# Logarithms, running sums, exponentials and coefficients of a recurrence: all heads at once, or head by head

## The chip, the cores and the metric

The kernel runs on one core of a Trainium2 chip. The metric is device time in microseconds, the median of several runs. A profiled execution is one more run, with its own time. Engines go by the profile's names: PE is TensorE (matmul), PEld its weight load, DVE is VectorE, ACT ScalarE, POOL GpSimd, SP SyncE. "L723" is line 723 of the kernel before.

## What is computed

One layer: layer norm, a projection, a short causal convolution, a second-order recurrence over 2048 positions for 4 heads with 128 states, an output projection, then a second layer norm and a mixture of 8 experts with a shared one. The part that matters here is the recurrence (x is 2048 x 128, `dt` is one number per position and head):

```python
dt = jnp.clip(jax.nn.softplus(dt_raw + dt_bias), DT_MIN, DT_MAX)
theta = THETA_BOUND * jax.nn.sigmoid(theta_raw)
A = theta * theta
kdamp = K_MAX * jax.nn.sigmoid(k_raw)
...
denom = 1.0 + dt_t[:, :, None] * kdamp + dt_t[:, :, None] ** 2 * A
v = (v - dt4 * A[None, :, None, :] * y + dt4 * u_t[..., None] * Bv_t[:, :, None, :]) / denom[:, :, None, :]
y = y + dt4 * v + dt4 * u_t[..., None] * By_t[:, :, None, :]
o = jnp.einsum('bhpn,bhn->bhp', y, Cy_t) + jnp.einsum('bhpn,bhn->bhp', v, Cv_t)
```

## The kernel before

The 2048 positions are 16 tiles of 128, and 4 tiles are a group (`NG` = 4 groups, `GT` = 4 tiles). The states lie on the 128 partitions. Running products of `denom` inside half tiles (`MID` = 64 positions) take the division out of the recurrence; they come as sums of logarithms. `KP` = 16 is the number of pairs (tile, head) of a group.

The front of a group makes its coefficients, in steps numbered by `F_...`:

- `xn`, transposed by TensorE; logits of `dt`; softplus; `dt` clipped; one row per pair.
- `F_BCAST` + h, h = 0 to 3: TensorE copies the rows of head h to all partitions (`HB`); ACT makes `den_of(h)` (L709, `avec`*dt + `kvec`) and copies dt into `ab` (L711); DVE multiplies the two (L965, 512 columns). Into `lden` comes dt*(kdamp + dt*A).
- `F_LOG`: one logarithm over all 2048 columns of `lden` (L716, bias 1).
- `F_SCAN`: two running sums of 1024 columns each (L972), backward for the first halves and forward for the second. `keep` is 0 where a half begins and so cuts the sum there.
- `inverse_den` (L723) and `running_den` (L726): two exponentials of 2048 columns into `de`.
- `beta` (L978): one product of 2048 columns, `de` x dt. `alpha` (L986): four instructions of 512, one per head, over the dt in `ab`. Its last one raises `ab_done`.
- `matrices` (DVE L1032 to L1057 and POOL L1373 to L1376), behind `ab_done`: the 2 x 2 step matrices. Then 32 steps of two DVE instructions (L1003) run the recurrence of all pairs of the group; the rest of the positions is filled in (L1082).

Then comes the pair loop of the group, `for k in range(MID_STEPS)` with 24 steps. Its pairs q run at k = 0 to 15: TensorE projects (L518), ACT squares (L773), DVE makes products (L1100, L1118, L1120), POOL makes `wt` (called `big` in the rows, L1362) and `vt` (L1365), TensorE multiplies (L540), DVE masks (`gtm`, L1108). Tiles end behind it: state to the next tile (`zz` L1128, `x` L1138 and L1139, `xi` L1142), `gate` on POOL (L1398), `y` on DVE (L1150), output projection, residual on DVE (L1156). The front of group g + 1 is laid into this loop by step numbers: denominators at k = 10 to 13, logarithm at ACT's k = 14, scans at k = 15 and 16, exponentials at k = 18 and 19, `beta` at k = 19, `alpha` at k = 20. Behind the loop come the second norm (`rstd` on POOL L1333, `xn` on DVE L932), the matrices of the next group between its parts, and the experts, whose matmuls run beside the next group's steps.

Each engine has one instruction queue in program order and waits on counting semaphores: `den_done`, `ln_den`, `lcum` (scans), `inv_den` and `de_done` (exponentials), `beta_done`, `ab_done`. For group 0 the front runs alone, ahead of everything else; the loop's step numbers order it too, but nothing stands between them.

ACT holds one table of functions at a time. Where the next function isn't in it, a load stands ahead of it (ACT_TABLE_LOAD in the rows).

## Time and profile before

| | |
|---|---|
| median of 2 runs | 580.72 us (580.05 to 581.39) |
| the profiled execution: time / span | 585.86 us / 584.1 us |
| mean granted TensorE clock | 0.893 of full |
| DVE busy | 483.9 us, 83% |
| PE / PEld busy | 440.9 / 349.7 us, 75% / 60% |
| ACT / POOL busy | 269.0 / 208.7 us, 46% / 36% |
| first step (L1003) of groups 0 to 3 at | 51.90, 172.51, 305.62, 436.50 us |

The span is what the profile's instructions cover, and the execution's own time has 1.76 us more around it. Durations below come from this one execution. The distance from one group's first step to the next is what a group costs.

### The profile page before, as it was taken

The numbers are of one execution on the slowest core, as the hardware profiler recorded it, in microseconds if no ns is written. First come the engines' busy times: TensorE is split into PE (matmuls) and PEld (weight loads), VectorE is DVE, ScalarE is ACT, GpSimd is POOL, SyncE is SP. The second block draws the span as 40 slices with busy tenths as digits, with TensorE's granted clock in tenths as the row PEclk, the third lists the DMA queues.
The fourth block names the chain that finished last, engine by engine and source line by source line (L and its number), as shares of the span: only waits on it lengthen the run. The fifth ranks groups of instructions, "written<-read, shape, count | busy, mean of one in ns | idle before, by whom it ended". The sixth has DMA issues, their size and how long they took to land.

```text
span 584.1 us, 9224 instructions
## 1 busy us (share of the span) xinstructions
PE 440.9 (75%) x3204; PEld 349.7 (60%) x3204; DVE 483.9 (83%) x1192; ACT 269.0 (46%) x435; POOL 208.7 (36%) x268
## 2 busy tenths in 40 slices
PE   2942007997979928897989928897989928996997
PEld 1832006885756727685857717785856717774675
DVE  5389998989799998879799998979799997784332
ACT  1641233555665524455646624455656624332532
POOL 2030006667610017547620007657620017774000
PEclk9968557999999959899979968999989959999799
DMA  7400000000000010000000000000000000000000
GB/s 231 121 1 1 0 0 1 3 2 2 0 1 0 2 36 2 1 1 1 2 1 1 2 18 1 2 2 0 1 2 0 2 18 2 2 2 1 1 0 19
DMA packets 8416, 7.04 MB, mean 12 GB/s; under 512 B 1578, under 2 KB 7603, under 8 KB 8243
## 3 DMA queue, kind: packets, MB, share of 16 engines
q1 hardware_dynamic: 8370, 6.46, 3.7%
q8 instruction: 26, 0.43, 0.3%
q14 instruction: 20, 0.16, 0.1%
HBM read 5.41 MB, written 1.05 MB: 11 GB/s over the span
## 4 chain that ended last, share of the span: by engine, by line
PE 25%; DVE 24%; POOL 10%; issue 8%; ACT 3%; POOLq 0%; DVEq 0%; ACTq 0%
PE HB L485 7%; DVE tp L1003 3%; DVE xr L1216 3%; POOL vt L1365 3%; PE OO L499 3%; PE RR L499 3%; POOL big L1362 2%; DVE mm L1120 2%; DVE mm L1082 2%; DVE hist L1003 2%; POOL rinv L1382 2%; DVE pr L1082 2%; PE BC L518 2%; PE HB L450 1%; DVE xn L932 1%
## 5 line engine op out<-in xcount | busy, mean ns | idle before, releaser
L1362 POOL TENSOR_TENSOR big<-mm 128x256 f32<-128x256 f32 x64 | 48.7, 762 | 262.8 <-DVE mm L1120 262.8
L518 PE MATMUL BC<-xnT,winT 128*128 128x128 f32 x512 | 76.0, 295 | 79.0 <-DVE mm L1120 78.8
L518 PEld LDWEIGHTS BC<-xnT,winT 128*128 128x128 f32 x512 | 67.6, 206 | 84.8 <-DVE mm L1120 81.3
L485 PE MATMUL HB<-xnT,w 128*128 128x512 f32 x144 | 74.8, 650 | 2.2 <-ACT gtm L837 1.2
L1365 POOL TENSOR_TENSOR vt<-mm 128x256 f32<-128x256 f32 x64 | 58.8, 919 | 0.0
L757 ACT ACTIVATE pr<-hist 128x512 f32<-128x512 f32 x32 | 34.0, 1112 | 51.5 <-DVE hist L1003 51.3
L779 ACT ACTIVATE big<-GV 128x256 f32<-128x256 f32 x64 | 24.5, 383 | 67.8 <-PE GV L542 66.8
L540 PE MATMUL GV<-big,vt 128*128 128x128 f32 x256 | 44.8, 301 | 11.7 <-POOL vt L1365 11.7
L1003 DVE TENSOR_TENSOR tp<-big,hist 128x256 f32<-128x256 f32 x124 | 51.9, 418 | 1.4
L1118 DVE TENSOR_TENSOR mm<-BC,pr 128x512 f32<-128x512 f32 x64 | 44.0, 688 | 5.0 <-POOL vt L1365 0.2
L540 PEld LDWEIGHTS GV<-big,vt 128*128 128x128 f32 x256 | 36.2, 204 | 18.2 <-POOL vt L1365 15.7
L1120 DVE TENSOR_TENSOR mm<-BC,pr 128x512 f32<-128x512 f32 x64 | 43.5, 680 | 0.0
L485 PEld LDWEIGHTS HB<-xnT,w 128*128 128x128 f32 x144 | 26.5, 206 | 27.9 <-issue 13.8
L499 PEld LDWEIGHTS RR<-w,gtm 128*128 128x128 f32 x288 | 35.1, 192 | 9.7 <-issue 6.7
L499 PEld LDWEIGHTS OO<-w,sqs 128*128 128x128 f32 x288 | 35.3, 192 | 8.4 <-issue 7.7
L773 ACT ACTIVATE hist<-BC 128x512 f32<-128x512 f32 x38 | 22.4, 595 | 35.3 <-PE BC L518 35.1
L1003 DVE TENSOR_TENSOR hist<-tp 128x128 f32<-128x128 f32 x128 | 36.4, 285 | 1.8
L499 PE MATMUL RR<-w,gtm 128*128 128x128 f32 x288 | 36.8, 278 | 0.8 <-ACT sqs L837 0.8
L499 PE MATMUL OO<-w,sqs 128*128 128x128 f32 x288 | 36.6, 277 | 0.0
L837 ACT ACTIVATE sqs<-HB,b 128x512 f32<-128x512 f32 x36 | 24.5, 687 | 21.7 <-PE HB L485 21.6
L837 ACT ACTIVATE gtm<-HB,b 128x512 f32<-128x512 f32 x36 | 24.4, 686 | 18.8 <-PE HB L485 18.8
L450 PE MATMUL HB<-xnT,taps 128*128 128x256 f32 x128 | 32.9, 414 | 0.0
(172 smaller groups left out, 1014.9 us busy)
## 6 DMA issues: line engine op xcount, KB each, us to landing
xr<-in_x SPq DMA_DIRECT2D x4, 256.0 KB, 4.9
winT<-in_w_inT SPq DMA_DIRECT2D x1, 1024.0 KB, 6.5
w<-in_rw SPq DMA_DIRECT2D x1, 1024.0 KB
out<-xr SPq DMA_DIRECT2D x4, 256.0 KB, 2.3
taps<-in_dw_wT SPq DMA_DIRECT2D x1, 512.0 KB, 3.7
w<-in_sw SPq DMA_DIRECT2D x2, 128.0 KB
winT<-in_w_inT SPq DMA_DIRECT2D x1, 130.0 KB, 2.6
winT<-in_w_inT SPq DMA_DIRECT2D x1, 128.0 KB, 3.3
```

What stands on the lines that cost most here:

```text
L450: last = pe.matmul(hb[:, j * 2 * TS:(j + 1) * 2 * TS], taps[:, k, j * 128:(j + 1) * 128], xt[:, o + k:o + k + 2 * TS], start=(k == 0), sto ...
L485: pe.matmul(hb[:], w1[:, e, i * 128:(i + 1) * 128], xnT2[:], start=True, stop=True)\
L499: last = pe.matmul(yb[:, c * TS:(c + 1) * TS], h[:, i, c * TS:(c + 1) * TS], w2[:, e, i, :], start=(i == 0), stop=(i == 1 and e != NE))
L518: last = pe.matmul(b[:, j * TS:(j + 1) * TS], winT[:, col:col + NS], xt, start=True, stop=True)
L540: pe.matmul(b[:, G_COLS], v[:, i, :], w[:, i, :], start=(i == 0), stop=(i == 1))
L757: last = act.activation(view(pr, slot, (SL, 4 * KP), (2 if f else -2, CHUNK)), view(hist, n * CHUNK % RING * ST + f * 4 * KP, (1, 4 * KP), ...
L837: act.activation(hh[n % 2][:, i, :], hb[:], ACT.Gelu, bias=b1[:, e, i:i + 1]).then_inc(h_free, 1)
L1003: dve.tensor_tensor(*args).then_inc(step, 1)
L1118: dve.tensor_tensor(m[:, 0:2], view(y, TS, (TS, 2), (0, 2), (1, TS)), view(pr, o + 1, (-1, 2), (SL, 2), (1, TS)), ALU.mult)
L1120: dve.tensor_tensor(m[:, 2:4], view(y, 0, (3 * TS, 2), (0, 2), (1, TS)), view(pr, W0 + o + 1, (0, 2), (SL, 2), (1, TS)), ALU.mult).then_in ...
L1362: pool.tensor_tensor(wt[q % 8][:], m[:, 0], m[:, 3], ALU.add)
L1365: pool.tensor_tensor(vt[q % 2][:], view(m, 5 * TS, (-3 * TS, 2), (1, TS)), view(m, 3 * TS, (TS, 2), (1, TS)), ALU.subtract).then_inc(wv_do ...
```

## The change

The work from the logarithm on is cut by head. `lden` is laid out by head, so that a head's 4 tiles lie together (256 columns for each direction).

- The logarithm becomes four of 512 columns, at ACT's steps `F_LOG` + h = 11 to 14, head h behind `den_done` of head h.
- The two scans of 1024 become eight of 256, two per head, at DVE's steps k = 13 to 16. In group 0 they stand between the denominators: the scans of a head follow the denominator of the next.
- The two exponentials of 2048 become eight of 512 (`powers`), inverse and plain of a head behind each other, all at ACT's k = 18.
- `beta` of 2048 becomes four of 512, and `coefficients` takes beta and alpha of a head behind each other, all at k = 19. Alpha of a head waits for its own beta.
- ACT is told to load the table `natural_log_exp_and_others`, at the start and at `F_EXP` of each later group. It holds both functions, so that the loads ahead of the logarithm and ahead of the first exponential go.

Not shown: `keep` has 256 columns in place of 1024.

```diff
@@ -75,10 +75,10 @@
 P_FIRST = (KP + 1, KP + 2)
-F_INV, F_BETA, F_DEN, F_ALPHA = KP + 2, KP + 3, KP + 3, KP + 4
-
-(F_STATS, F_XN, F_XNT, F_LOGITS, F_EXP, F_LOG1P, F_ROWS, F_BCAST, F_LOG, F_SCAN, F_CENTRE) = (
-    1, 2, 3, 5, 6, 7, 8, 9, 13, 15, 17)
+F_INV, F_COEF = KP + 2, KP + 3
+
+(F_STATS, F_XN, F_XNT, F_LOGITS, F_EXP, F_LOG1P, F_ROWS, F_BCAST, F_LOG, F_SCAN) = (
+    1, 2, 3, 5, 6, 7, 8, 9, 11, 13)
 def due(g, k, lag):
@@ -280,9 +280,10 @@
             if what == 3:
                 fill_op(row(f, 1 - f, 1), row(f, 1 - f, 0), tmp(f), ALU.add)
-        den_of = lambda h: view(lden, h * MID, (NH * MID, GT), (KP * MID, 2), (1, MID))
-        powers = lambda o: view(de, o, (MID + 1, 2), (SL, KP), (1, MID))
-        logs = lden[:].rearrange("p (f k t) -> p f k t", f=2, k=KP)
+        HC = GT * MID
+        den_of = lambda h: view(lden, h * HC, (MID, GT), (NH * HC, 2), (1, MID))
+        logs_of = lambda h: view(lden, h * HC, (NH * HC, 2), (MID, GT), (1, MID))
+        powers_of = lambda o, h: view(de, o + h * SL, (MID + 1, 2), (NH * SL, GT), (1, MID))
         block = ctx.enter_context(nc.Block())
         LN1, LN2 = 0, 1
@@ -694,6 +695,8 @@
                     hb = h_read("logits", g)
                     act.activation(lraw, hb[:, 0:KP], ACT.Copy).then_inc(h_free, 1)
                 if k == F_EXP:
+                    if g:
+                        act.preload_act_table_set("natural_log_exp_and_others")
                     act.wait_ge(dt_e, g + 1)
                     act.activation(le, lx, ACT.Exp).then_inc(dt_exp, 1)
                 if k == F_ROWS:
@@ -704,26 +707,26 @@
                     hb = h_read("bcast", g, h)
                     if h == 0 and g:
-                        act.wait_ge(de_done, g)
+                        act.wait_ge(de_done, NH * g)
                         act.wait_ge(fill, FILL_OPS * g)
                     act.activation(den_of(h), hb[:].rearrange("p (c f t) -> p c f t", c=GT, f=2), ACT.Identity,
                                    bias=kvec[:, h:h + 1], scale=avec[:, h:h + 1])
                     act.activation(view(ab, DTN + h * SL, (NH * SL, GT), (1, TS)), by_tile(hb[:]), ACT.Copy)\
                         .then_inc(h_free, 1)
-                if k == F_LOG:
-
-                    act.wait_ge(den_done, NH * (g + 1))
-                    act.activation(lden[:], lden[:], ACT.Ln, bias=1.0).then_inc(ln_den, 1)
-
-            def inverse_den(g):
-                act.wait_ge(lcum, 2 * (g + 1))
+                if 0 <= k - F_LOG < NH:
+
+                    h = k - F_LOG
+                    act.wait_ge(den_done, NH * g + h + 1)
+                    act.activation(logs_of(h), logs_of(h), ACT.Ln, bias=1.0).then_inc(ln_den, 1)
+
+            def powers(g):
                 if g:
                     act.wait_ge(wv_done, KP * g)
-                act.activation(powers(PC), logs, ACT.Exp, scale=-1.0).then_inc(inv_den, 1)
-
-            def running_den(g):
-                act.activation(powers(0), logs, ACT.Exp).then_inc(de_done, 1)
+                for h in range(NH):
+                    act.wait_ge(lcum, NH * g + h + 1)
+                    act.activation(powers_of(PC, h), logs_of(h), ACT.Exp, scale=-1.0).then_inc(inv_den, 1)
+                    act.activation(powers_of(0, h), logs_of(h), ACT.Exp).then_inc(de_done, 1)
             def front_late(g, what, i):
                 hb = h_read(what, g, i)
@@ -837,14 +840,14 @@
                     act.activation(hh[n % 2][:, i, :], hb[:], ACT.Gelu, bias=b1[:, e, i:i + 1]).then_inc(h_free, 1)
+            act.preload_act_table_set("natural_log_exp_and_others")
             act.wait_ge(ld_s, LD_S)
             act.activation(sgt[:, 2 * NH:4 * NH], sgt[:, 0:2 * NH], ACT.Exp, scale=-1.0).then_inc(prep_a, 1)
             act.wait_ge(cst_g, 1)
             act.wait_ge(prep, 1)
             for k in range(MID_STEPS):
                 front_early(0, k)
-            inverse_den(0)
-            running_den(0)
+            powers(0)
             act.wait_ge(ld_w, LD_W)
             for i in range(2):
@@ -873,9 +876,7 @@
                                 front_late(g + 1, what, 0)
                     if g + 1 < NG:
                         if k == F_INV:
-                            inverse_den(g + 1)
-                        if k == F_DEN:
-                            running_den(g + 1)
+                            powers(g + 1)
                 if g + 1 < NG:
                     front_late(g + 1, "u", 1)
                     front_late(g + 1, "z", 1)
@@ -959,30 +960,32 @@
                         dve.wait_ge(ub_done, GT * (g - 1))
                     dve.tensor_scalar(dtts[g % 2][:], lp[0], DT_MIN, DT_MAX, ALU.max, ALU.min).then_inc(dt_done, 1)
                 if 1 <= k - F_BCAST < 1 + NH:
-
-                    h = k - F_BCAST - 1
-                    dve.wait_ge(h_free, h_read_of("bcast", g, h))
-                    dve.tensor_tensor(den_of(h), den_of(h), view(ab, DTN + h * SL, (NH * SL, GT), (MID, 2), (1, MID)),
-                                      ALU.mult).then_inc(den_done, 1)
-                if 0 <= k - F_SCAN < F_CENTRE - F_SCAN:
-
-                    dve.wait_ge(ln_den, g + 1)
-                    f = k - F_SCAN
-                    run = view(lden, KP * MID if f else KP * MID - 1, (1 if f else -1, KP * MID))
-                    dve.tensor_tensor_scan(run, keep[:], run, 0.0, ALU.mult, ALU.add if f else ALU.subtract)\
-                        .then_inc(lcum, 1)
-
-            def beta(g):
-
-                dve.wait_ge(inv_den, g + 1)
-                dve.tensor_tensor(view(ab, PC + 1, (SL, KP), (1, TS)), view(de, PC + 1, (SL, KP), (1, TS)),
-                                  view(ab, DTN, (SL, KP), (1, TS)), ALU.mult).then_inc(beta_done, 1)
-
-            def alpha(g):
-
-                dve.wait_ge(beta_done, g + 1)
-                dve.wait_ge(de_done, g + 1)
+                    denominators(g, k - F_BCAST - 1)
+                if 0 <= k - F_SCAN < NH:
+                    log_sums(g, k - F_SCAN)
+
+            def denominators(g, h):
+                dve.wait_ge(h_free, h_read_of("bcast", g, h))
+                dve.tensor_tensor(den_of(h), den_of(h), view(ab, DTN + h * SL, (NH * SL, GT), (MID, 2), (1, MID)),
+                                  ALU.mult).then_inc(den_done, 1)
+
+            def log_sums(g, h):
+
+                dve.wait_ge(ln_den, NH * g + h + 1)
+                for f in range(2):
+                    run = view(lden, NH * HC + h * HC if f else (h + 1) * HC - 1, (1 if f else -1, HC))
+                    last = dve.tensor_tensor_scan(run, keep[:], run, 0.0, ALU.mult, ALU.add if f else ALU.subtract)
+                last.then_inc(lcum, 1)
+
+            def coefficients(g):
+
+                head = lambda t, o: view(t, o, (NH * SL, GT), (1, TS))
                 for h in range(NH):
+                    dve.wait_ge(inv_den, NH * g + h + 1)
+                    dve.tensor_tensor(head(ab, PC + 1 + h * SL), head(de, PC + 1 + h * SL), head(ab, DTN + h * SL),
+                                      ALU.mult).then_inc(beta_done, 1)
+                    dve.wait_ge(beta_done, NH * g + h + 1)
+                    dve.wait_ge(de_done, NH * g + h + 1)
                     last = dve.scalar_tensor_tensor(out=view(ab, h * SL + 1, (NH * SL, GT), (1, TS)),
                                                     in0=view(de, h * SL, (NH * SL, GT), (1, TS)),
                                                     scalar=avec[:, h:h + 1],
@@ -1256,10 +1259,14 @@
             for k in range(TAPS):
                 last = dve.tensor_tensor(taps[:, k, :], taps[:, k, :], winT[:, COL_U:COL_U + DI], ALU.mult)
             last.then_inc(taps_done, 1)
-            for k in range(F_XNT, MID_STEPS):
+            for k in range(F_XNT, F_BCAST):
                 front_early(0, k)
-            beta(0)
-            alpha(0)
+            denominators(0, 0)
+            for h in range(1, NH):
+                denominators(0, h)
+                log_sums(0, h - 1)
+            log_sums(0, NH - 1)
+            coefficients(0)
             for part in range(3):
                 matrices(0, part)
             for g in range(NG):
@@ -1294,10 +1301,8 @@
                             state(tile)
                     if g + 1 < NG:
                         front_early(g + 1, k)
-                        if k == F_BETA:
-                            beta(g + 1)
-                        if k == F_ALPHA:
-                            alpha(g + 1)
+                        if k == F_COEF:
+                            coefficients(g + 1)
                 dve.wait_ge(x2_done, GT * (g + 1))
                 norm_stats(LN2, g)
                 if g + 1 < NG:
```

DVE's queue in the front of group 0, from the denominators to the first instruction of the matrices, before (L965 denominators, L972 scans, L978 beta, L986 alphas):

```order
L965 TENSOR_TENSOR lden<-lden,ab 128x4x2x64 x4
L972 SCALAR_TENSOR_TENSOR lden<-keep,lden 128x1024 x2
L978 TENSOR_TENSOR ab<-de,ab 128x16x128
L986 SCALAR_TENSOR_TENSOR ab<-de,avec,ab 128x4x128 x4
L1032 TENSOR_TENSOR mm<-ab 128x512 x2
```

and after (L969, L977, L985, L989 in the same order), as far as beta and alpha of the first head:

```order
L969 TENSOR_TENSOR lden<-lden,ab 128x4x2x64 x2
L977 SCALAR_TENSOR_TENSOR lden<-keep,lden 128x256 x2
L969 TENSOR_TENSOR lden<-lden,ab 128x4x2x64
L977 SCALAR_TENSOR_TENSOR lden<-keep,lden 128x256 x2
L969 TENSOR_TENSOR lden<-lden,ab 128x4x2x64
L977 SCALAR_TENSOR_TENSOR lden<-keep,lden 128x256 x4
L985 TENSOR_TENSOR ab<-de,ab 128x4x128
L989 SCALAR_TENSOR_TENSOR ab<-de,avec,ab 128x4x128
```

The scans of heads 0 and 1 have moved in front of the last two denominators, and three more pairs of beta and alpha follow.

DVE's queue in the pair loop of a group that has a next one, from the state of its third tile (k = 14) to `y` of that tile (k = 17), before:

```order
L1142 TENSOR_TENSOR xi<-x 128x512
L1100 TENSOR_TENSOR BC<-BC,de 128x256
L1118 TENSOR_TENSOR mm<-BC,pr 128x512
L1120 TENSOR_TENSOR mm<-BC,pr 128x512
L1108 TENSOR_TENSOR gtm<-GV,causal 128x128
L972 SCALAR_TENSOR_TENSOR lden<-keep,lden 128x1024
L1108 TENSOR_TENSOR gtm<-GV,causal 128x128
L972 SCALAR_TENSOR_TENSOR lden<-keep,lden 128x1024
L1150 TENSOR_TENSOR y<-OO,gate 128x256
```

and after:

```order
L1145 TENSOR_TENSOR xi<-x 128x512
L977 SCALAR_TENSOR_TENSOR lden<-keep,lden 128x256 x2
L1103 TENSOR_TENSOR BC<-BC,de 128x256
L1121 TENSOR_TENSOR mm<-BC,pr 128x512
L1123 TENSOR_TENSOR mm<-BC,pr 128x512
L1111 TENSOR_TENSOR gtm<-GV,causal 128x128
L977 SCALAR_TENSOR_TENSOR lden<-keep,lden 128x256 x2
L1111 TENSOR_TENSOR gtm<-GV,causal 128x128
L977 SCALAR_TENSOR_TENSOR lden<-keep,lden 128x256 x2
L1153 TENSOR_TENSOR y<-OO,gate 128x256
```

The two long scans of the steps 15 and 16 are now the short ones of heads 2 and 3; those of head 1 stand behind `xi`, and those of head 0 one step earlier still, behind the last denominator (k = 13).

## Rows read from the trace of the kernel before

**Rows 1.** The page: busy us of each engine, share of the span, instructions.

```profile
PE 440.9 (75%) x3204; PEld 349.7 (60%) x3204; DVE 483.9 (83%) x1192; ACT 269.0 (46%) x435; POOL 208.7 (36%) x268
```

**Rows 2.** Busy time per engine from 125 to 147 us, the pair loop's end.

```profile
125.00:147.00 22.00, 18.14 (x178) 14.66 (x176) 21.04 (x32) 12.15 (x24) 16.86 (x15) 1.00 0.01 2
```

**Rows 3.** Timeline of group 0's front: start us, us, engine, line, operation, idle before.

```profile
18.94 0.69 DVE L965 TENSOR_TENSOR lden<-lden,ab 128x512 f32<-128x512 f32 x1 [4.20 <-ACT ab L711]
...
22.84 0.78 ACT L709 ACTIVATE lden<-HB,kvec,avec 128x512 f32<-128x512 f32 x1 [0.44 <-PE HB L435]
...
24.12 1.28 ACT L716 ACT_TABLE_LOAD   x1
...
25.41 1.91 ACT L716 ACTIVATE lden<-lden 128x2048 f32<-128x2048 f32 x1
...
27.36 4.47 DVE L972 TENSOR_TENSOR_SCAN lden<-keep,lden 128x1024 f32<-128x1024 f32 x2 [2.53 <-ACT lden L716]
...
31.86 1.92 ACT L723 ACTIVATE de<-lden 128x2048 f32<-128x2048 f32 x1 [3.24 <-DVE lden L972]
33.69 1.91 ACT L726 ACTIVATE de<-lden 128x2048 f32<-128x2048 f32 x1
33.82 2.29 DVE L978 TENSOR_TENSOR ab<-de,ab 128x2048 f32<-128x2048 f32 x1 [1.99 <-ACT de L723]
...
36.15 2.74 DVE L986 SCALAR_TENSOR_TENSOR ab<-de,avec,ab 128x512 f32<-128x512 f32 x4
...
38.92 2.63 DVE L1032 TENSOR_TENSOR mm<-ab 128x512 f32<-128x512 f32 x2
...
51.90 0.43 DVE L1003 TENSOR_TENSOR tp<-big,start 128x256 f32<-128x256 f32 x1
```

**Rows 4.** ACT's groups by line: 512 columns (count, busy us, mean ns).

```profile
L773 ACT ACTIVATE hist<-BC 128x512 f32<-128x512 f32 x38 | 22.4, 595 | 35.3 <-PE BC L518 35.1
```

**Rows 5.** The scans' line: duration in ns, least, median and longest.

```profile
L972 DVE TENSOR_TENSOR_SCAN lden<-keep,lden x8: 2266/2560/2839, 27.4 to 408.1; 128x1024 f32<-128x1024 f32 x8
```

**Rows 6.** Timeline of DVE, group 1's front in group 0's pair loop and behind.

```profile
132.16 1.16 DVE L965 TENSOR_TENSOR lden<-lden,ab 128x512 f32<-128x512 f32 x1
...
136.97 1.22 DVE L1139 TENSOR_TENSOR x<-tr,zz 128x512 f32<-128x512 f32 x1
...
141.17 2.83 DVE L972 TENSOR_TENSOR_SCAN lden<-keep,lden 128x1024 f32<-128x1024 f32 x1
...
144.11 2.56 DVE L972 TENSOR_TENSOR_SCAN lden<-keep,lden 128x1024 f32<-128x1024 f32 x1
147.28 0.42 DVE L1150 TENSOR_TENSOR y<-OO,gate 128x256 f32<-128x256 f32 x1 [0.61 <-issue]
...
151.55 2.28 DVE L978 TENSOR_TENSOR ab<-de,ab 128x2048 f32<-128x2048 f32 x1
153.87 3.09 DVE L986 SCALAR_TENSOR_TENSOR ab<-de,avec,ab 128x512 f32<-128x512 f32 x4
156.89 0.41 DVE L1150 TENSOR_TENSOR y<-OO,gate 128x256 f32<-128x256 f32 x1
...
163.74 1.10 DVE L932 TENSOR_SCALAR xn<-xr,mv,rstd 128x128 f32<-128x128 f32 x4
```

**Rows 7.** Timeline of POOL in the same stretch.

```profile
127.56 0.72 POOL L1398 TENSOR_TENSOR gate<-rcb,szT 128x256 f32<-128x256 f32 x1
...
132.72 1.19 POOL L1365 TENSOR_TENSOR vt<-mm 128x256 f32<-128x256 f32 x1
...
141.81 2.71 POOL L1365 TENSOR_TENSOR vt<-mm 128x256 f32<-128x256 f32 x1
144.48 2.70 POOL L1398 TENSOR_TENSOR gate<-rcb,szT 128x256 f32<-128x256 f32 x1
...
157.04 1.53 POOL L1373 TENSOR_TENSOR hist<-ab 128x512 f32<-128x512 f32 x1 [2.62 <-DVE ab L986]
...
162.01 1.47 POOL L1333 TENSOR_TENSOR rstd<-mv,mhalf 128x4 f32<-128x4 f32 x1
```

More of the change, by code:

```diff
@@ L127, in build @@
         ones = sb("ones", 128, 1)
-        keep = sb("keep", NS, KP * MID)
+        keep = sb("keep", NS, GT * MID)
         eps_l2 = sb("eps_l2", 128, 1)
@@ L1242, in _ @@
             dve.wait_ge(cst, 1)
-            dve.memset(view(keep, 0, (MID, KP), (1, 1)), 0.0).then_inc(cst, 1)
+            dve.memset(view(keep, 0, (MID, GT), (1, 1)), 0.0).then_inc(cst, 1)
             dve.wait_ge(cst, 2)
```

## The prediction

> **What bounds the kernel now.** I read the busy shares first [rows 1]: VectorE (DVE) is busy for 483.9 of 584.1 us and no engine comes near it. A share is an average, so I then asked two stages what they are made of.
>
> The first is the front of group 0, before any step of the recurrence can run. Read [rows 3] from top to bottom and no two of the long pieces lie side by side: the last head's denominator comes off ScalarE at 24.11, a table load of 1.28 us follows, one logarithm of all heads (25.41 to 27.32), two scans (27.36 to 31.83), the first exponential (31.86 to 33.78), beta (33.82 to 36.11), alpha (36.15 to 38.89), and only then the matrices (38.92) and the first step (51.90). VectorE, ScalarE and GpSimd wait for one another in turn. What is saved here arrives at the first step undiminished.
>
> The second is the same work for groups 1 to 3, laid into the pair loop of the group before. There VectorE is busy for 21.04 of 22.00 us [rows 2]: its queue, read in order [rows 6], has hardly a hole between 125 and 147. Here it does not matter how early an operand is there; what counts is how long VectorE needs for its list. Two things in [rows 6, 7] set that: the bare durations, and collisions with GpSimd. Where both engines work on SBUF operands at once, one stands still: the scan at 141.17 takes 2.83 us against 2.27 us undisturbed [rows 5], GpSimd's `vt` beside it 2.71 us and its `gate` beside the second scan 2.70 us, against 0.72 us for a gate alone [rows 7]. They take turns, one whole instruction each.
>
> **The change, part by part. Prices.** A VectorE product of two SBUF operands takes 0.69 us for 512 columns and 2.29 us for 2048 [rows 3], so 1.04 ns a column and 0.15 us fixed. An undisturbed scan of 1024 takes 2.27 us [rows 5], so 2.07 ns a column beside the same fixed part, and a scan of 256 is estimated at 0.53 + 0.15 = 0.68 us. Two scans together take 4.47 us [rows 3], 0.06 less than twice 2.27: the next starts 0.06 before the end. So a head's two scans cost about 1.3 us and eight scans follow each other in 8 x 0.62 = 4.96 us. On ScalarE two exponentials of 2048 start 1.83 us apart at a duration of 1.92 [rows 3], an overlap of 0.09; 512 columns take 0.60 us [rows 4], so short ones follow each other every 0.5 us.
>
> *A rule that speaks against the change.* [Rows 3] show that VectorE pays a fixed 0.15 us for each instruction, of which 0.06 to 0.09 overlaps. The Trainium skill, "VectorE: DVE Perf Modes", section on the TRN2 errata, says the same of SBUF operands: many small tiles pay the latency for each tile, and it advises tiles of 512 elements or more. The change goes to 256. With the 58 cycles at 0.96 GHz that the Trainium skill has there, six more scans and three more betas in a group would cost an estimated 0.54 us.
>
> *Group 0.* The third head's denominator leaves ScalarE at 22.84 - 0.44 = 22.40 [rows 3]. The first head's logarithm now stands right there, with no load ahead of it: 22.3 to 22.9. VectorE then does scans of head 0 (22.95 to 24.25), denominator 2 (to 24.87), scans 1 (24.81 to 26.10; its logarithm is done at about 24.6), denominator 3 (to 26.73), scans 2 (to 27.96), scans 3 (to 29.19). VectorE itself is the bound from 22.95 on; logarithms 2 and 3 (done at 25.5 and 27.35) lie beside it. The exponentials follow the last logarithm on ScalarE, one inverse and one plain for a head each 1.0 us: first inverse done at 27.9, last exponential at 31.4. Beta and alpha of head 0 start when the scans end. Alpha of a head waits for beta of the same head, which costs the 0.04 us seen between beta and alpha; four alphas in 2.74 us are 0.73 us each with an overlap of 0.06 [rows 3]; one head takes 0.69 + 0.04 + 0.73 - 0.06 = 1.40 us, and the inputs of head h are there before 29.1 + 1.4 h. Alpha 3 ends at 34.8, the matrices start at 34.8 in place of 38.92: **4.1 us gained**. Of that the load of the logarithm is 1.3 us, the logarithm beside the denominators 1.9, and the rest the exponentials beside the scans, less the longer VectorE list. The load ahead of Silu stays and moves with the rest. Bounds: 5 us if the fixed part of a short scan is nothing, 3 us if it is twice 0.15.
>
> *The loads.* Eight go, two for each of four groups (the logarithm's and the one of the exponential behind it), 1.28 us each. In the loop they are worth nothing by themselves: the first stands on ScalarE ahead of the logarithm, where VectorE needs the result only some us later, and the second ends before VectorE comes to beta at 151.55 [rows 6]; their cover is the fully booked VectorE. On the load itself [rows 3] show 24.11 (denominator done) to 25.41 (logarithm starts), 1.30 us in all. The Trainium skill, "ScalarE: Activation LUTs", section on what the load costs, adds a drain of about 1.38 us to the load, 2.66 us for a switch; by that the first group would gain 1.4 us more. Between the rows there is no place for it, so I leave it out.
>
> *Groups 1 to 3, each.* Scans: eight in 4.96 us for two that took 2.83 + 2.56 [rows 6] less an overlap of 0.07, 5.32 us, of which 0.56 + 0.29 over the undisturbed 2.27 were collisions. They move: heads 0 and 1 now stand at steps 13 and 14 of the loop, heads 2 and 3 where the two long ones were. I follow the turns that [rows 7] show. Head 0 comes right behind the denominator at 132.16, with GpSimd's `vt` (132.72) still owed its turn: +0.58. Head 1 comes behind `xi`, when GpSimd has caught up: nothing, and the third of the collisions of `x` and `xi` (1.22 us against 0.69 at 136.97) goes, -0.4. Head 2 comes right behind the products that start `wt` and `vt` on GpSimd: +0.5 twice. Head 3 meets `gate`: +0.4. So the scans come to about 4.96 + 2.0 = 7.0 us, +1.65, less 0.4, less the 0.61 us for which `y` waited for the late gate at 147.28 [rows 6, 7], since a gate between short scans is done at about 146.6: **+0.4 to +0.6 at `y`**. Beta and alpha: 5.6 us for 2.32 + 3.02 [rows 6], +0.26, and one collision with the last `gate` in place of the one that is in the 3.09, +0.15. Behind the last alpha, `ab_done` releases GpSimd's matrices (157.04), behind which on GpSimd's queue stands the `rstd` of the second norm (162.01 to 163.48), for which `xn` (163.74) waits with 0.26 us to spare [rows 6, 7]. So of about 0.86 at alpha 0.6 arrives at `xn`, which starts both the experts and the rest of the matrices: **+0.6 us a group**, 1.8 for three. Between the bounds: without any collision 0.36 less for the scans and the wait of 0.61 gone, -0.9; with a turn of 0.58 lost at five of the eight scans and two of the eight coefficients, +2.5. I take the value worked out turn by turn.
>
> Sum: -4.1 + 1.8 = -2.3 us. The profiled execution took 585.86 us (584.10 and 1.76 around it), so 583.6 there; it stands 5.1 us above the median of 580.72, and the forecast is **578.4 us**.
>
> **The rivals.** *The turns cost more than the front gives.* In the pair loop VectorE's list goes from 7 to 16 instructions a group on which GpSimd can collide (two scans, beta and four alphas; now eight scans, four betas and four alphas). From 4.1/3 = 1.4 us a group on the kernel is slower. At 2.5 us it is -4.1 + 7.5 = +3.4, 584.1 us. For it speaks that VectorE has no hole to hide in [rows 2]; against it that GpSimd has 15 instructions in those 22 us and the larger ones lose turns already [rows 2, 7].
>
> *The loop gains too.* If short scans let GpSimd through without loss, each group is 0.9 us shorter: -4.1 - 2.7 = -6.8, 573.9 us. For it speaks the 2.7 us for which `vt` and `gate` stood still [rows 7]; against it that those waits reached VectorE as only 0.61 us.
>
> *The front doesn't reach the first step,* because something else ends there, GpSimd's matrices or Silu. Then 1.8 us are lost and nothing gained, 582.5 us. Against it: both are released by the same ends that move.
>
> **How the numbers follow.** Forecast case (575.5 to 581.5) 0.58, loop gains too 0.17, turns cost more 0.14, front without effect 0.07, none of these 0.04. The range 574.0 to 583.0 takes in the forecast's own bounds, most of the second and the fourth case. A measurement of this kernel tells about 2% (11.6 us) from no change; no case reaches 569.1 or 592.3 us, so within 2% 0.96, faster 0.02, slower 0.02.
>
> **What would show it.** First step at about 47.8 us in place of 51.90, the matrices at 34.8; eight loads fewer; undisturbed scans of 0.68 us; scans of up to 1.25 us in the loop, `vt` and `gate` there no longer above 2 us; no wait of `y` for its gate; the time from one group's first step to the next longer by some 0.6 us. I am wrong if a short scan's fixed part is far above 0.15 us, if the scans in the loop lose no turns, or if the wait for `xn` moves otherwise than alpha.

## The result, and the profile after

The changed kernel takes 585.27 us (median), the kernel before 581.16 us in the same comparison: a ratio of **1.0084 [1.0063, 1.0106]**, slower by about 0.8% where 0.4% faster was forecast, and outside the range of 574.0 to 583.0. By the bound of 2% it is "no change". The profiled execution shown here took 580.74 us (span 579.0) and is one of the shortest of the changed kernel, while that of before, 585.86 us, was a long one of its kernel; so a difference of the two spans is no measurement, and the stages have to be compared one by one. The ratios leave out executions in a slower state that every kernel shows now and then, the medians given beside them do not, so where the two differ (e1 below) the ratio counts.

The page of after, line of the engines (busy us, share, instructions), answers to [rows 1]:

```profile
PE 442.2 (76%) x3204; PEld 350.4 (61%) x3204; DVE 490.0 (85%) x1228; ACT 262.0 (45%) x463; POOL 197.9 (34%) x268
```

VectorE has 6.1 us more, GpSimd 10.8 us less, ScalarE 7.0 us less. The front of group 0 in after (timeline: start us, us, engine, line, operation, idle before), to be laid beside [rows 3]:

```profile
22.33 0.63 ACT L720 ACTIVATE lden<-lden 128x512 f32<-128x512 f32 x1
...
22.99 1.27 DVE L977 TENSOR_TENSOR_SCAN lden<-keep,lden 128x256 f32<-128x256 f32 x2 [1.61 <-ACT lden L720]
...
26.53 2.43 DVE L977 TENSOR_TENSOR_SCAN lden<-keep,lden 128x256 f32<-128x256 f32 x4
...
28.88 0.67 DVE L985 TENSOR_TENSOR ab<-de,ab 128x512 f32<-128x512 f32 x1
...
31.46 1.28 ACT L741 ACT_TABLE_LOAD   x1
...
32.75 0.84 ACT L741 ACTIVATE uT<-HB,biasu 128x256 f32<-128x256 f32 x2
...
33.75 0.75 DVE L989 SCALAR_TENSOR_TENSOR ab<-de,avec,ab 128x512 f32<-128x512 f32 x1
...
34.53 2.63 DVE L1035 TENSOR_TENSOR mm<-ab 128x512 f32<-128x512 f32 x2
...
47.52 0.43 DVE L1006 TENSOR_TENSOR tp<-big,start 128x256 f32<-128x256 f32 x1
```

The logarithm, the scans and the exponentials now lie beside each other; the matrices start at 34.53 and the first step at 47.52, 4.4 us earlier than before. Eight loads are gone in all (27 before, 19 after). The load that is left goes straight over into the next activation (31.46 + 1.28 = 32.74, then 32.75).

The scans' line in after (duration in ns, least, median and longest; first and last start), against [rows 5]:

```profile
L977 DVE TENSOR_TENSOR_SCAN lden<-keep,lden x32: 659/684/1245, 23.0 to 403.9; 128x256 f32<-128x256 f32 x32
```

VectorE in the pair loop of group 0 in after, against [rows 6]. Its loop begins 4.38 us earlier, when the steps of group 0 are done: at 83.22 where it was 87.60 (first step plus 35.70 us of steps in both).

```profile
128.03 1.24 DVE L969 TENSOR_TENSOR lden<-lden,ab 128x512 f32<-128x512 f32 x1
129.20 1.79 DVE L977 TENSOR_TENSOR_SCAN lden<-keep,lden 128x256 f32<-128x256 f32 x2
...
133.61 1.23 DVE L1141 TENSOR_TENSOR x<-tr,zz 128x512 f32<-128x512 f32 x1
...
136.00 0.69 DVE L1145 TENSOR_TENSOR xi<-x 128x512 f32<-128x512 f32 x1
136.62 1.27 DVE L977 TENSOR_TENSOR_SCAN lden<-keep,lden 128x256 f32<-128x256 f32 x2
...
139.71 2.31 DVE L977 TENSOR_TENSOR_SCAN lden<-keep,lden 128x256 f32<-128x256 f32 x2
...
142.13 1.55 DVE L977 TENSOR_TENSOR_SCAN lden<-keep,lden 128x256 f32<-128x256 f32 x2
143.60 0.39 DVE L1153 TENSOR_TENSOR y<-OO,gate 128x256 f32<-128x256 f32 x1
...
147.94 0.68 DVE L985 TENSOR_TENSOR ab<-de,ab 128x512 f32<-128x512 f32 x1
...
153.92 0.42 DVE L1153 TENSOR_TENSOR y<-OO,gate 128x256 f32<-128x256 f32 x1
...
160.79 1.10 DVE L933 TENSOR_SCALAR xn<-xr,mv,rstd 128x128 f32<-128x128 f32 x4
```

Each start less its loop's start gives what the loop has lost by then: `y` 60.38 for 59.68, 0.70 us later; beta 0.77 later, `y` behind the last alpha 1.41 later, `xn` 1.43 later. `y` no longer waits. GpSimd beside it, against [rows 7]:

```profile
140.36 1.12 POOL L1370 TENSOR_TENSOR vt<-mm 128x256 f32<-128x256 f32 x1
141.57 0.98 POOL L1403 TENSOR_TENSOR gate<-rcb,szT 128x256 f32<-128x256 f32 x1
```

Most of what the prediction reads on VectorE, ScalarE and GpSimd is there, but 1.43 us arrive at `xn` where 0.6 were forecast. The test that the prediction named itself says the same: group 0 takes 122.03 us from its first step to the next group's (47.52 to 169.55), where it took 120.61 (51.90 to 172.51). Three times 1.42 us are 4.3 us, which takes back what the front gained; it doesn't make the kernel slower.

What no step of the prediction looked at is TensorE. Here is its wait in front of the third tile's output, in the kernel before, with the instruction of VectorE that it waits for (the value in brackets is the idle time ahead of it):

```profile
138.22 1.09 DVE L1142 TENSOR_TENSOR xi<-x 128x512 f32<-128x512 f32 x1
...
139.42 0.44 PE L589 MATMUL OO<-gtm,ub 128*64 128x128 f32 x4 [1.78 <-issue]
139.66 0.64 PE L591 MATMUL OO<-big,xi 128*64 128x128 f32 x8
```

and in after:

```profile
136.80 0.44 PE L590 MATMUL OO<-gtm,ub 128*64 128x128 f32 x4 [2.83 <-issue]
137.04 0.99 PE L592 MATMUL OO<-big,xi 128*64 128x128 f32 x8
```

The scans of head 0 (1.79 us at 129.20) now stand on VectorE ahead of that tile's state `xi`. It ends at 136.69, and TensorE goes on 0.11 us later, as it does in the kernel before (139.31 and 139.42); it waits 2.83 us in place of 1.78. The eight products behind the wait take 0.99 us in place of 0.64: they run at TensorE's lower clock. In front of the second norm TensorE waits 1.34 to 1.54 us in place of 1.0. Both waits are longer in each of the three pair loops. What the lower clock costs at this place shows in the busy times (window, length, busy us of PE, PEld, DVE, ACT, POOL with counts, granted clock, DMA share, GB/s):

```profile
136.80:140.20 3.40, 3.40 (x28) 3.07 (x29) 3.30 (x7) 0.00 (x0) 0.53 (x1) 0.55 0.00 0
```

TensorE is busy all the time, but so is VectorE, for 3.30 of 3.40 us: VectorE loses next to nothing here.

### The profile page after: what moved, and what is told of

Read it like the earlier page. It is cut to its first block, busy times and chain, and to the rows that moved or that the text cites. A ratio compares the mean times of both kernels' runs of the same rounds, so it can differ in the third digit from the quotient of the medians.

```text
span 579.0 us, 9300 instructions
## 1 busy us (share of the span) xinstructions
PE 442.2 (76%) x3204; PEld 350.4 (61%) x3204; DVE 490.0 (85%) x1228; ACT 262.0 (45%) x463; POOL 197.9 (34%) x268
## 4 chain that ended last, share of the span: by engine, by line
PE 39%; DVE 28%; POOL 11%; issue 8%; ACT 4%; POOLq 0%; DVEq 0%; ACTq 0%
PE HB L486 9%; DVE tp L1006 4%; PE OO L500 4%; PE RR L500 3%; PE BC L519 3%; DVE hist L1006 3%; DVE mm L1085 3%; POOL rinv L1387 3%; DVE mm L1123 3%; DVE pr L1085 3%; PE GV L541 2%; PE OO L592 2%; DVE xr L1219 2%; PE RR L575 2%; PE HB L451 2%
## 5 line engine op out<-in xcount | busy, mean ns | idle before, releaser
L1367 POOL TENSOR_TENSOR big<-mm 128x256 f32<-128x256 f32 x64 | 47.5, 742 | 266.7 <-DVE mm L1123 266.5
L1370 POOL TENSOR_TENSOR vt<-mm 128x256 f32<-128x256 f32 x64 | 54.5, 852 | 0.0
L1103 DVE TENSOR_TENSOR BC<-BC,de 128x256 f32<-128x256 f32 x64 | 27.1, 424 | 7.7 <-ACT hist L776 4.4
```

Of the source, the lines that this page charges most:

```text
L1367: pool.tensor_tensor(wt[q % 8][:], m[:, 0], m[:, 3], ALU.add)
L1370: pool.tensor_tensor(vt[q % 2][:], view(m, 5 * TS, (-3 * TS, 2), (1, TS)), view(m, 3 * TS, (TS, 2), (1, TS)), ALU.subtract).then_inc(wv_do ...
```

## The experiments

All ratios are to the kernel before on the same chip, with a 95% interval. "Clock" is the median, over the executions that the ratio counts, of the granted clock over the span.

| run | what it is | us | before | ratio | clock |
|---|---|---|---|---|---|
| e1_front_only | group 0 by head, groups 1–3 as before | 579.18 | 582.14 | 0.9924 [0.9890, 0.9959] | 0.889 |
| e2_loop_only | group 0 as before, groups 1–3 by head | 588.05 | 582.14 | 1.0124 [1.0072, 1.0176] | 0.893 |
| e3_after_later | the change, group 0's front held up | 589.85 | 582.14 | 1.0127 [1.0080, 1.0174] | 0.887 |
| e4_before_later | before, front held up | 584.84 | 582.14 | 1.0052 [1.0036, 1.0069] | 0.904 |
| e5_scan_cut | loops: logarithm and scans by head only, each exponential in two halves | 582.55 | 581.39 | 0.9992 [0.9953, 1.0030] | 0.897 |
| e6_coef_cut | loops: exponentials, beta, alpha by head only | 580.68 | 581.39 | 0.9968 [0.9933, 1.0003] | 0.904 |
| e7_old_place | the change, scans where they were before | 585.58 | 581.39 | 1.0055 [1.0018, 1.0093] | 0.888 |
| e8_table_only | loops whole, but with one table | 577.57 | 581.39 | 0.9925 [0.9892, 0.9958] | 0.903 |
| e9_change_filled | the change, TensorE kept busy in two waits | 579.50 | 581.42 | 0.9957 [0.9913, 1.0000] | 0.915 |
| e10_front_filled | e8, kept busy alike | 577.38 | 581.42 | 0.9932 [0.9908, 0.9956] | 0.915 |
| e11_change_again | the change | 586.09 | 581.42 | 1.0070 [1.0034, 1.0106] | 0.890 |
| e12_longer_list | e8 and two fills a loop on VectorE | 578.91 | 581.42 | 0.9950 [0.9932, 0.9968] | 0.900 |
| e13_fill_tail | the change, busy in the first wait only | 585.41 | 581.25 | 1.0069 [1.0037, 1.0100] | 0.896 |
| e14_fill_norm | the change, busy in the second only | 583.67 | 581.25 | 1.0017 [0.9975, 1.0058] | 0.900 |
| e15_before_filled | before, kept busy alike | 582.05 | 581.25 | 1.0002 [0.9976, 1.0028] | 0.909 |

The kernels before themselves had median clocks of 0.897 to 0.903. Except for e9, e10 and e13 to e15, which repeat products, and the fills, the work is the same in all.

**Which part loses (e1 to e4).** A test for the group chooses between the form by head and the form of before. The additive reading was that the loops of groups 1 to 3 simply cost more than worked out; the rival, that the loss hangs on when group 0's front ends, so that later work meets other work.

```diff
+SPLIT = (0,)                  # e2: (1, 2, 3); e3: all; e4: none
-if 0 <= k - F_SCAN < NH:
+if 0 <= k - F_SCAN < NH and g in SPLIT:
     log_sums(g, k - F_SCAN)
+if k in (15, 16) and g not in SPLIT:   # one scan of 1024, as before
 ...
+for _ in range(8):            # e3 and e4, ahead of group 0's beta
+    link(dve.memset(pad[:], 0.0))      # 128 x 512, chained
```

> Group 0 head by head, groups 1 to 3 as before. Theory L (the cuts cost in the pair loop: 585.3 - 581.2 plus the 4.4 us that the front gained, 8.5 us over three groups, 2.8 us each): 581.2 - 4.4 = 576.8 us. Theory C (the cuts cost the loop a few tenths, and what decides is where TensorE's stretches at the lower clock fall once everything starts 4.4 us earlier): not bound to that sum; 577 to 587 us, with the granted clock of the loops differing from before.

> Group 0 as before, groups 1 to 3 head by head. Theory L: 581.2 + 8.5 = 589.7 us. Theory C: 579 to 584 us, since the loops begin where they began before and the cuts themselves move a group by less than 1 us.

> The change whole, with eight fills of 512 columns on VectorE ahead of beta and alpha of group 0, so that the first step comes about 4.4 us later, where it was before. Theory L: 585.3 + 4.4 = 589.7 us. Theory C: the delay does not add up; 579 to 585 us.

> The kernel before with the same eight fills ahead of beta and alpha of group 0: first step about 4.4 us later. Theory L: 581.2 + 4.4 = 585.6 us. Theory C: not the sum; anything from 580 to 590 us, with other stretches at the lower clock than before.

Measured, by the ratios: the front alone gains 0.76% (4.4 us), the loops alone lose 1.24% (7.2 us, 2.4 a group); together +2.8 us, of the sign of the result. The intervals are 2 to 3 us to either side. With the fills the first step is at 52.82 in e3 and at 55.13 in e4: e3 starts 2.3 us earlier and is 0.75% (4.4 us) longer, so its loops lose 6.7 us, 2.2 a group, though its front ends later than that of before. The time at which the front ends isn't the cause; the loops lose wherever they lie.

**Which cut loses, and is it the place (e5 to e8).**

```diff
+def cut_scan(g): return g == 0     # e5, e7: True
+def cut_coef(g): return g == 0     # e6, e7: True
+SCAN_AT = (13, 14, 15, 16)         # e7: (15, 15, 16, 16)
-if 0 <= k - F_SCAN < NH:
-    log_sums(g, k - F_SCAN)
+for h in range(NH):
+    if cut_scan(g) and k == SCAN_AT[h]:
+        log_sums(g, h)
```

> Group 0 as in the change; in groups 1 to 3 only logarithm and scans head by head, at the change's steps 13 to 16; exponentials (each in two halves of 1024), beta and alpha of all heads at once; one table everywhere. Theory P (place: the scans of heads 0 and 1 stand ahead of the state of the third tile and hold TensorE up, 2.8 us in place of 1.8 us in its longest wait of the loop, behind which its clock falls): most of the loss of the loops is here, 583 to 585 us against 579.2 of the version with group 0 alone. Theory K (each cut costs VectorE its fixed part, wherever it stands): 579.2 + 3 x 0.7 = 581.3 us.

> Group 0 as in the change; in groups 1 to 3 logarithm and scans of all heads at once, at the old steps; exponentials, beta and alpha head by head; one table everywhere. Theory P: 579.2 to 580.5 us, since nothing ahead of the tiles' states is longer. Theory K: 579.2 + 3 x 0.64 = 581.1 us.

> The change whole, but in groups 1 to 3 the scans of heads 0 and 1 stand at step 15 and those of heads 2 and 3 at step 16, where the two long ones stood. Theory P: TensorE's wait at the third tile is 1.8 us again, 579.5 to 582 us. Theory K: as many cuts as in the change, 585 us.

> Group 0 as in the change; groups 1 to 3 as before, all heads at once, but with the one table, so without the loads ahead of logarithm and exponential. Both theories: the loads in the loop lie beside VectorE's list and are worth nothing, 579.2 us, the same as with group 0 alone; a gain over 2 us would say that the loads were on the path after all.

Measured: e8, whose loops have the long scans but no table loads around them, stands where e1 stands (0.9925 and 0.9924), so the loads in the loops are worth nothing that could be told from the noise (about 2 us to either side of each), as forecast. Against e8 the cut scans cost 0.67% (3.9 us), the cut coefficients 0.43% (2.5 us); both together, e7, 1.30% (7.6 us). The interval of each difference is 0.5% or so, so the cost of the coefficients by themselves isn't clear of the noise. In e7 the scans are back at their old steps, and TensorE's wait at the third tile is as short as in the kernel before:

```profile
135.33 0.44 PE L618 MATMUL OO<-gtm,ub 128*64 128x128 f32 x4 [1.78 <-issue]
```

Yet the kernel is as slow as the change: neither the place of the scans nor this longer wait is needed for the loss. That left "each cut costs VectorE's list so much". But the list doesn't account for 7.6 us: `xn` in the profile above is 1.43 us late, 4.3 us in three loops.

**TensorE's clock (e9 to e12).** The new theory: what the loops lose beyond VectorE's list is TensorE at the lower of its two clocks, 1.2 in place of 2.4 GHz, after waits that the change made longer (this last part is not borne out by the traces below). The test gives TensorE something to do in these waits and takes no work from any engine: the products of the third tile are made three times over into the same bank, and twelve transposes of the identity stand ahead of the second norm's wait. In e12 the rival is tested: VectorE's list longer, nothing cut.

```diff
-for h in range(NH):
+again = 3 if tile % GT == 2 and tile // GT < NG - 1 else 1
+for h in [h for _ in range(again) for h in range(NH)]:
     last = pe.matmul(RR[rows(h), ...
 # second norm of groups 0 to 2: the bank first, then
+for _ in range(12):
+    pe.transpose(hb[:, 0:TS], ident[:], ident[:])
+pe.wait_ge(ln_xn, ln_index(kind, g) + 1)
 # e12, VectorE, in groups 1 to 3
+if g and k in (13, 15): link(dve.memset(pad[:], 0.0))
```

> The change whole, with work without effect for TensorE where it waits longest in the loops of groups 0 to 2: the first product of the third tile's tail is done three times, and 12 transposes stand ahead of the wait for the second norm. Theory M (the cuts lengthen VectorE's list by about 1.3 us a group, 4 us, which takes the 4.4 us of the front away; the other 4 us are stretches in which TensorE's clock falls behind its longer waits): granted clock 0.90 or more in place of 0.888, 580 to 583 us. Theory N (VectorE's list alone costs 2.5 us a group and more, the clock is without effect): 585 us or more.

> Group 0 head by head, groups 1 to 3 all heads at once with one table, and the same work without effect on TensorE. Theory M: 575.5 to 577.5 us, granted clock above 0.906. Theory N: 577.6 us or a little more, since the added work can only be in the way.

> The change as it is, beside the others on one chip. Both theories: 584.5 to 586.5 us, granted clock about 0.888.

> Group 0 head by head, groups 1 to 3 all heads at once with one table, and in each loop two fills of 512 columns on VectorE (0.65 us each) at the steps 13 and 15, so that its list is 1.3 us longer with nothing cut. Theory M: 577.6 + 3.9 = 581.5 us and some more for stretches at the lower clock, 582 to 585 us. Theory N: the cuts themselves are what costs, so 581.5 us and no change of the clock.

Measured: the same change that takes 586.09 us takes **579.50 us when TensorE has more to do**: 6.6 us less, at a clock of 0.915 in place of 0.890. Filling gives e8 nothing beyond the noise (577.57 and 577.38, ratios 0.9925 and 0.9932). The three pair loops, first in e11 (columns as above):

```profile
83.40:169.80 86.40, 74.67 (x620) 61.33 (x621) 78.66 (x164) 43.31 (x88) 48.28 (x63) 0.95 0.01 1
211.60:308.10 96.50, 84.38 (x617) 69.36 (x617) 80.91 (x166) 42.78 (x87) 48.69 (x64) 0.85 0.00 1
349.90:439.00 89.10, 77.54 (x615) 63.28 (x616) 81.05 (x166) 42.10 (x87) 49.07 (x64) 0.90 0.00 1
```

then in e9:

```profile
83.20:169.60 86.40, 78.02 (x647) 63.87 (x648) 78.65 (x163) 43.29 (x88) 48.30 (x63) 0.95 0.01 1
211.40:300.00 88.60, 77.64 (x648) 63.22 (x649) 80.99 (x167) 43.42 (x88) 49.03 (x64) 0.97 0.01 1
341.70:431.90 90.20, 78.88 (x647) 64.28 (x648) 81.04 (x167) 43.37 (x88) 49.10 (x64) 0.95 0.00 1
```

and in e10:

```profile
83.20:168.50 85.30, 77.02 (x647) 63.42 (x648) 76.85 (x154) 42.54 (x79) 51.45 (x63) 0.96 0.01 1
210.30:297.80 87.50, 77.14 (x648) 63.28 (x649) 79.16 (x158) 42.68 (x79) 52.21 (x64) 0.96 0.01 1
339.60:427.00 87.40, 77.29 (x647) 63.35 (x648) 79.10 (x157) 42.62 (x79) 52.23 (x64) 0.96 0.01 1
```

VectorE is as busy in e11's second loop as in e9's (80.91 and 80.99 us) and the loop is 7.9 us longer, at 0.85 in place of 0.97. Where that is, a finer window of e11 shows:

```profile
241.00:258.00 17.00, 17.00 (x87) 14.91 (x87) 12.21 (x21) 5.26 (x10) 8.14 (x10) 0.51 0.00 1
```

For 17 us TensorE is never idle and works at the lower clock: for this long it is the bound, and VectorE, busy for 12.21 us of it, waits for it, 4.25 and 2.87 us in two places:

```profile
247.63 0.29 DVE L1159 TENSOR_TENSOR xr<-OO,xr 128x128 f32<-128x128 f32 x1 [4.25 <-PE OO L613]
...
260.62 0.29 DVE L1111 TENSOR_TENSOR gtm<-GV,causal 128x128 f32<-128x128 f32 x1 [2.87 <-PE GV L543]
```

Group 1 of e11 takes 138.33 us from first step to first step, that of e9 130.35. TensorE's timeline just ahead and inside:

```profile
238.37 0.28 PE L428 MATMUL HB<-ident,dtt 128*16 128x128 f32 x1 [0.32 <-DVE dtt L961]
240.10 1.16 PE L519 MATMUL BC<-xnT,winT 128*128 128x128 f32 x8 [1.45 <-DVE mm L1123]
...
252.51 2.08 PE L519 MATMUL BC<-xnT,winT 128*128 128x128 f32 x8
```

Ahead of the fall TensorE had one product of 0.28 us between two waits, the second of 1.45 us for VectorE; the same eight products take 1.16 us before and 2.08 us inside the stretch. But these two waits are not among those that the change made longer: 0.32 or 0.33 and 1.45 us stand at this place in the kernel before, in e8, e9 and e10 too, and in e9 the clock is 1.00 from 240 to 258 us all the same. And the clock falls there without any cut. The kernel before (group 1 takes 133.11 us, in e15 without the stretch 129.33) has it for 7 us, and one execution of e1, whose loops are those of before, for the same 17 us (137.33 us for the group, in e10 129.28); first before, then e1:

```profile
244.00:251.00 7.00, 7.00 (x34) 6.44 (x33) 2.74 (x7) 2.41 (x5) 4.18 (x6) 0.51 0.00 0
241.00:258.00 17.00, 17.00 (x86) 14.90 (x86) 11.68 (x20) 5.02 (x10) 7.61 (x10) 0.50 0.00 1
```

The falls that do come right behind the two longer waits, in after at 137 and 164 us and again at 267 and 294 us, cost its groups nothing that shows: 122.03 and 130.48 us against 122.10 and 130.35 in e9, which has none there. (The longer one in after's group 2, from 397 to 403 us, may have cost 1 us: 131.34.) So it counts where the clock falls. Inside the loop, from 240 to 258 us, TensorE is busy for 18.00 of 18.00 us in after even at the full clock (VectorE for 15.61), and a fall costs about half its length (8.0 of 17, 3.8 of 7 us); at the loop's end VectorE is the bound and a short one costs next to nothing.

The part of the loss that is VectorE's list can be read from the same traces: groups 0 and 1 take 121.00 and 129.28 us in e10 and 122.10 and 130.35 us in e9, with no such fall in any of the four, 1.1 us a group.

In e9 the first filled wait is down to 1.11 us and the products behind it run at the full clock, against the 0.99 us of after:

```profile
136.77 0.44 PE L624 MATMUL OO<-gtm,ub 128*64 128x128 f32 x4 [1.11 <-issue]
137.01 0.64 PE L626 MATMUL OO<-big,xi 128*64 128x128 f32 x8
```

Of this clock the Trainium skill ("TensorE: Matmul & The Clock Gate", section "What's actually happening") says that it has two levels and that how busy the engine has lately been decides between them. The runs agree: with the products added, the median clock rose from 0.890 to 0.915 (e11, e9), from 0.903 to 0.915 (e8, e10) and from 0.903 to 0.909 (before, e15). Only in the first pair did the time fall with it, so the mean clock alone doesn't tell the time.

In e12 VectorE's list grows by 2 fills in each loop, as its line shows (ns):

```profile
L1013 DVE MEMSET pad<- x6: 485/485/485, 129.0 to 398.4; 128x512 f32 x6
```

That is 2.9 us in all, of which the kernel shows about 1.3 to 1.5 (578.91 against 577.57; 0.9950 against 0.9925 of e8), with an interval of 2 us to either side. Both theories had it above 581; neither was right. The clock hardly moved (0.900 against 0.903): a longer list by itself doesn't bring it down. Whether the list passes on in full can't be told from this.

**Which of the two waits, and is it the filling itself (e13 to e15).** The edits are those of e9, one at a time on the change, and both on the kernel before.

> The change whole, only the first product of the third tile's tail done three times (TensorE's wait of 2.8 us in each loop filled). Theory W (this wait is the one behind which the clock falls): 579.5 to 581 us, granted clock 0.905 or more. Theory X (it is the wait for the second norm, 1.4 us): 584 to 586 us, clock about 0.89. Halves of both: 582 to 583 us.

> The change whole, only the 12 transposes without effect ahead of the second norm. Theory W: 584 to 586 us, clock about 0.89. Theory X: 579.5 to 581 us, clock 0.905 or more. Halves of both: 582 to 583 us.

> The kernel before with both pieces of work without effect on TensorE. If the filling takes away what the change brought in, the kernel before, whose longest wait there is 1.8 us, gains little: 580 to 581.5 us, clock 0.91. If filling is simply good for every kernel by as much as for the change (6.6 us): 575 us.

Measured: filling gives the kernel before nothing (1.0002), so it isn't a gain by itself. On the change the first wait alone gives nothing (1.0069, as e11), the second alone about half with a wide interval (1.0017 [0.9975, 1.0058]), both 0.9957. Of e14 there is no trace to lay beside these. Apart from stretches at the start of each pair loop and at the program's end, which every trace has, e13's profile has the lower clock at 164–168, 294–301, 372–376 and 427–434 us; e9's has one such stretch, 371–375, and e10's none. Why it needs both fills isn't settled, and neither is how they keep the clock up inside the loops: the costly stretches don't begin at the filled waits, and they lie elsewhere from one execution to the next.

## Why the prediction was wrong, step by step

**Front of group 0: held.** Matrices at 34.53 (34.8 forecast), first step at 47.52 (47.8), -4.4 us (-4.1, bounds 3 to 5). Prices held: a short scan takes 0.66 to 0.68 us (0.68). The sentence on the load left out 1.4 us that a drain behind a load would bring by the Trainium skill, "ScalarE: Activation LUTs", section "What ACT_TABLE_LOAD costs"; the logarithm at 22.33 stands where it was put and the one load shown passes into the next activation within 0.01 us, so the trace shows no such drain.

**Loads in the loops worth nothing: held** by e8 against e1, as far as runs with some 2 us of noise each can tell.

**Groups 1 to 3 on VectorE: right in kind, too small at its end.** `y` lost its wait and came 0.70 us later (0.4 to 0.6 forecast, though the terms 1.65, 0.4 and 0.61 leave 0.64). The collision forecast to go did go: `xi`, the third of `x`, `x` and `xi`, took 0.69 us in place of 1.09. `vt` and `gate` are at 1.2 us or less in the rows shown. Then it was off: beta and alpha cost 0.64 us more (0.41 forecast), and all of the 1.41 us arrived at `xn`, 1.43 and not 0.6. The 0.26 us that were taken off are what GpSimd's `rstd` leaves to spare. VectorE's own queue, on which `y` stands behind the last alpha and the sums of the norm behind `y`, has nothing to spare there: the instruction ahead of `xn` runs from 163.13 to 163.81 us before and from 160.19 to 160.87 us after. So the term "+0.6 us a group" is 1.4 in after's group 0 and 1.1 in e9 against e10; the medians with TensorE kept busy give 579.50 - 577.38 = 2.1 us, 0.7 a group, with an interval of 1 us to either side.

**The sum: the step that failed.** It ended at -4.1 + 1.8 = -2.3 us because, of a loop, "what counts is how long VectorE needs for its list", and because that list was put at 0.6 us a group. At 1.1 to 1.4 us the sum is -4.4 + 3.3 to 4.3, close to nothing. The rest, which makes the kernel slower, isn't in VectorE's list, which is as long in e11's second loop as in e9's: unfilled, a loop costs 2.4 us (e2) to 2.8 us (e11 against e8). With TensorE kept busy in all three kernels the ratios are 1.0002 (before), 0.9932 (front) and 0.9957 (change): -0.70% or 4.1 us for the front, +0.25% or 1.5 us for the loops, a sum near the forecast, though its interval is some 3 us to either side. Without, the change stands at 586.09 us, 6.6 us above its filled form. The missing term is TensorE at half its clock at places where it is the bound, for 17 us in e11, where group 1 is 8.0 us longer than in e9. [Rows 2] gave the wrong comfort: they show the loop's end, 125 to 147 us, where VectorE is the bound; further inside the loop TensorE has no hole even at the full clock.

**The rivals.** "The turns cost more than the front gives" named the sign, the place and nearly the size (584.1 us at 2.5 us a group). Its mechanism covers at most a part: VectorE's list costs 0.7 to 1.4 us a group, at or under the 1.4 from which that rival decides, and the scans in after's first loop came to 6.92 us (1.79, 1.27, 2.31 and 1.55) where the forecast itself had 7.0; the rest is bound up with TensorE's clock. "The loop gains too" and "front without effect" fell with e2 and e1.

**What is shown and what argued.** Shown: the loss is in the loops (e1, e2), doesn't hang on the place of the scans (e7), and most of it goes when TensorE gets work to do in two waits (e9), which does nothing for the kernels without cuts (e10, e15). Read from single traces: the lower clock costs time where TensorE is the bound. Not shown: why the cut loops meet it at the costly places more than the others do, and how the filling prevents that. That the two longer waits make the clock fall can't be all of it: e7 has only the second of them (1.54 to 1.57 us), and the falls right behind them cost after's groups 0 and 1 nothing.

**A better version.** The front by head and the loops whole, e8, beats both kernels: 0.9925 [0.9892, 0.9958] of before, as do e1 and e10. It takes the 4 us of the front and leaves the loops' waits nearly as they were (1.8 us at the third tile, 1.2 in front of the second norm).

## What to carry to other kernels

Cut a chain into pieces where engines wait for one another in turn, as in a front; where an engine is fully booked and others feed on it, leave its pieces whole. When a forecast counts only one engine's list, look through the whole loop for stretches in which TensorE is busy all the time, and at the granted clock there: a fall in such a stretch costs time, one where another engine is the bound next to none. A profile's single execution doesn't show this reliably, and the mean clock over many doesn't by itself either (e10 raised it and gained nothing); here it took work added to TensorE, on the kernel and on those it is compared with, to tell.

## What the runs showed of the hardware that was not expected

Work added to TensorE made a kernel shorter: 24 products of two instructions each and 36 transposes (3288 instructions of PE on the page of e9, 3204 before and after), 579.50 us for 586.09. With nothing changed, executions of the change range from 580.67 us at a clock of 0.896 to 589.15 us at 0.883; the two profiled ones, 580.74 and 588.48 us, have their stretches at the lower clock in different places. And such a stretch of 3 us cost nothing at the loop's end, while one of 17 us inside the loop cost 8 us.
